# Putting the first mixture of experts' answers back after the expert loop, with the second router's bias row moved out of the front

## What was changed

The tasks `rn`, `rb` and `rb_copy` (the second router's bias row) leave the front's list, from which the order and the fill products are made; their VectorE part moves into `prepare(0)`, their matmuls behind the gate and up products of expert 4, the copy behind VectorE's work of expert 5. Gate and up get two PSUM banks each. The down product has weights and data swapped, so that the answer comes out transposed (features on partitions) and is stored by sequence, expert and slot in `yT`. Nothing is put back inside the loop. After it, eight transposes turn `yT` per sequence into `yb`, ScalarE and VectorE copy half of it each, and eight products (one per sequence, 128 slots x 64 rows) scatter it, which VectorE adds half by half. The gated choice `selT` is made by four transposes ahead of the loop instead of eight in it, from one GpSimd product instead of two. Four groups of three dense bf16 products stand in the tail, and three ahead of the loop are gone.

```diff
-    add("rn", 0, 0, "DVE", 1.15, ("rest_in", 0, 0), ("neg_bias", 0, 0))
-    add("rb", 0, 0, "PE", 0.6, ("rn", 0, 0), ("y", LAYERS - 1, 0))
-    add("rb_copy", 0, 0, "DVE", 0.17, ("rb", 0, 0))
...
-        selg = early_kd[:, 0:E0 * P].rearrange("p (e t g c) -> p e t g c", t=TILES, g=2, c=CAP)
-        rn_b = early_kd[:, E0 * P:E0 * P + P]
-        yn = g[:, P:P + 2 * D].rearrange("p (k d) -> p k d", d=D)
+        selg = early_kd[:, 0:TE * CAP].rearrange("p (k c) -> p k c", c=CAP)
+        rn_b = sb("rn_b", [P, P])
...
-        selT = kT[:].rearrange("p u (e q) -> p (u e) q", q=P)
+        selT, yT = of(floor), kT[:].rearrange("p u (b e c) -> p (u b) e c", e=E0, c=CAP)
         xe = sig[:].rearrange("p k (e b c) -> p (k e) b c", b=B, c=CAP)
         silu, h0 = [of(run), of(decay)], [xc[:], a2[:]]
+        yb = [of(loga).rearrange("p (b d) -> p b d", d=D), of(h).rearrange("p (b d) -> p b d", d=D)]
...
-        bank_g, bank_u, bank_n = bank_c[0], bank_c[1], bank_y
-        put = [wide_x[:, 0, 0:D], wide_x[:, 1, 0:D], wide_w[:, 0, 0:D], wide_w[:, 1, 0:D]]
-        spread = [bank_g, bank_u]
+        bank_g, bank_u, bank_n, bank_t = [bank_c[0], bank_y[0]], [bank_c[1], bank_y[1]], bank_x, [bank_w, bank_f]
+        spread = [bank_g[0], bank_u[0]]
...
-            keep_warm(3, bank_f)
-
-            def turn_choices(k):
-
-                pe.wait_ge(selg_ready, 2)
-                for e in range(4 * k, 4 * k + 4):
-                    last = nc.tensor.transpose(bank_n[1][:, (e % 4) * P:(e % 4 + 1) * P], selg[:, e, :, :, :].rearrange("p t g c -> p (t g c)"),
-                                               chip.ident[:])
-                last.then_inc(selT_ps, 1)
+            pe.wait_ge(selg_ready, 1)
+            for t in range(TILES):
+                last = nc.tensor.transpose(bank_w[:, t * P:(t + 1) * P],
+                                           selg[:, t * E0:(t + 1) * E0, :].rearrange("p e c -> p (e c)"), chip.ident[:])
+            last.then_inc(selT_ps, 1)
 
             def answer(e):
 
                 pe.wait_ge(h0_ready, e + 1)
-                if e == 1:
-                    pe.wait_ge(selT_sb, 2)
-                elif e >= 2:
-                    pe.wait_ge(yn_sb, e - 1)
+                if e >= 2:
+                    pe.wait_ge(yT_sb, e - 1)
                 for n in range(M):
-                    last = nc.tensor.matmul(bank_n[e % 2][:, 0:D], h0[e % 2][:, n * COLS:(n + 1) * COLS],
-                                            chip.down0[:, e * M + n, :], start=(n == 0), stop=(n == M - 1))
-                last.then_inc(yn_ps, 1)
-
-            def put_back(e):
-
-                if e == 0:
-                    pe.wait_ge(selT_sb, 1)
-                elif e == 4:
-                    pe.wait_ge(selT_sb, 2)
-                pe.wait_ge(yn_sb, e + 1)
-                for t in range(TILES):
-                    strip = slice(32 * t, 32 * t + 32)
-                    last = nc.tensor.matmul(put[t], selT[strip, e, :], yn[strip, e % 2, :], start=(e == 0), stop=(e == E0 - 1))
-                last.then_inc(put_ps, 1)
+                    last = nc.tensor.matmul(bank_n[e % 2][:, 0:COLS], chip.down0[:, e * M + n, :],
+                                            h0[e % 2][:, n * COLS:(n + 1) * COLS], start=(n == 0), stop=(n == M - 1))
+                last.then_inc(yT_ps, 1)
 
             pe.wait_ge(chip.ffn0_in, 16 * 3)
             pe.wait_ge(xe_sa, 1)
             pe.wait_ge(xe_sd, 1)
             for e in range(E0):
+                if e >= 2:
+                    pe.wait_ge(h0_ready, e - 1)
                 tokens = xe[:, e, :, :].rearrange("p b c -> p (b c)")
-                for w, dst, free in ((chip.gate0, bank_g, silu_ready), (chip.up0, bank_u, h0_ready)):
-                    if e:
-                        pe.wait_ge(free, e)
+                for w, dst in ((chip.gate0, bank_g[e % 2]), (chip.up0, bank_u[e % 2])):
                     for n in range(M):
                         last = nc.tensor.matmul(dst[:, n * COLS:(n + 1) * COLS], w[:, e, n * P:(n + 1) * P], tokens,
                                                 start=True, stop=True)
                     last.then_inc(gu_ps, 1)
-                if e == 1:
-                    pe.wait_ge(selT_sb, 1)
-                if e < 2:
-                    turn_choices(e)
+                if e == 4:
+                    pe.wait_ge(rn_ready, 1)
+                    pe.wait_ge(chip.bias_in, 16 * (2 * TPH + 1))
+                    nc.tensor.matmul(bank_f[:, 0:E1], rn_b[:], chip.weight("router1"), start=True, stop=False)
+                    nc.tensor.matmul(bank_f[:, 0:E1], chip.ones[:], chip.rb_row[:], start=False, stop=True).then_inc(rb_ps, 1)
                 if e:
                     answer(e - 1)
-                if e >= 2:
-                    put_back(e - 2)
+            keep_warm(3, bank_w)
             answer(E0 - 1)
-            put_back(E0 - 2)
-            put_back(E0 - 1)
+
+            keep_warm(3, bank_w)
+            pe.wait_ge(yT_sb, E0)
+            pe.wait_ge(rb_done, 1)
+            for q in range(2):
+                for n in range(4):
+                    last = nc.tensor.transpose(bank_t[q][:, n * D:(n + 1) * D],
+                                               yT[:, 4 * q + n, :, :].rearrange("p e c -> p (e c)"), chip.ident[:])
+                last.then_inc(yb_ps, 1)
+            keep_warm(3, bank_y[0][:])
+            for u in both:
+                pe.wait_ge((yb_sa, yb_sd)[u], 1)
+                for t in tiles_of(u):
+                    for g in range(2):
+                        b = 2 * t + g
+                        last = nc.tensor.matmul(spread[u][S * g:S * g + S, (t - TPH * u) * D:(t - TPH * u + 1) * D],
+                                                selT[:, b * S:(b + 1) * S], yb[u][:, b - HB * u, :], start=True, stop=True)
+                last.then_inc(put_ps, 1)
+            keep_warm(3, bank_y[0][:])
...
+            act.wait_ge(selT_ps, 1)
+            nc.scalar.activation(selT, bank_w, ACT.Identity).then_inc(selT_sb, 1)
+
             def copy_answers(e):
-                act.wait_ge(yn_ps, e + 1)
-                if e >= 2:
-                    act.wait_ge(put_ps, e - 1)
-                nc.scalar.activation(yn[:, e % 2, :], bank_n[e % 2][:, 0:D], ACT.Identity).then_inc(yn_sb, 1)
+                act.wait_ge(yT_ps, e + 1)
+                nc.scalar.activation(yT[:, :, e, :], bank_n[e % 2][:, 0:COLS].rearrange("p (b c) -> p b c", c=CAP),
+                                     ACT.Identity).then_inc(yT_sb, 1)
 
             for e in range(E0):
                 act.wait_ge(gu_ps, 2 * e + 1)
                 if e >= 2:
                     act.wait_ge(h0_ready, e - 1)
-                nc.scalar.activation(silu[e % 2], bank_g[:], ACT.Silu).then_inc(silu_ready, 1)
-                if e < 2:
-                    act.wait_ge(selT_ps, e + 1)
-                    nc.scalar.activation(selT[:, 4 * e:4 * e + 4, :].rearrange("p e q -> p (e q)"), bank_n[1][:], ACT.Identity).then_inc(selT_sb, 1)
+                nc.scalar.activation(silu[e % 2], bank_g[e % 2][:], ACT.Silu).then_inc(silu_ready, 1)
                 if e:
                     copy_answers(e - 1)
             copy_answers(E0 - 1)
+            act.wait_ge(yb_ps, 1)
+            nc.scalar.activation(yb[0].rearrange("p b d -> p (b d)"), bank_t[0][:], ACT.Identity).then_inc(yb_sa, 1)
...
-            for g in range(2):
-                half = slice(S * g, S * g + S)
-                nc.gpsimd.tensor_tensor(
-                    selg[half, :, :, g, :].rearrange("p e t c -> p t e c"), sel[half].rearrange("p (t e) c -> p t e c", e=E0),
-                    chip.aff[half, 0:TE].rearrange("p (t e) -> p t e", e=E0).unsqueeze(3).broadcast_to([S, TILES, E0, CAP]),
-                    ALU.mult).then_inc(selg_ready, 1)
-                pool.wait_ge(selg_ready, g + 1)
+            nc.gpsimd.tensor_tensor(selg, sel, chip.aff[:, 0:TE].unsqueeze(2).broadcast_to([P, TE, CAP]), ALU.mult).then_inc(selg_ready, 1)
...
             def prepare(k):
 
                 if k == 0:
+                    nc.vector.tensor_scalar(chip.rw[:], chip.weight("router1"), chip.weight("rn_g"), None, ALU.mult)
+                    nc.vector.tensor_scalar(rn_b[:], chip.ones[:], chip.weight("rn_b"), None, ALU.mult).then_inc(rn_ready, 1)
...
-                    dve.wait_ge(yn_ps, e - 1)
-                nc.vector.tensor_tensor(h0[e % 2], silu[e % 2], bank_u[:], ALU.mult).then_inc(h0_ready, 1)
+                    dve.wait_ge(yT_ps, e - 1)
+                nc.vector.tensor_tensor(h0[e % 2], silu[e % 2], bank_u[e % 2][:], ALU.mult).then_inc(h0_ready, 1)
...
+                if e == 5:
+                    dve.wait_ge(rb_ps, 1)
+                    nc.vector.tensor_copy(chip.rb[:], bank_f[:, 0:E1]).then_inc(rb_done, 1)
+            dve.wait_ge(yb_ps, 2)
+            nc.vector.tensor_copy(yb[1].rearrange("p b d -> p (b d)"), bank_t[1][:]).then_inc(yb_sd, 1)
+            for u in both:
+                dve.wait_ge(put_ps, u + 1)
```

(19 more changed lines are left out.)

## The program it belongs to

```python
x = x + L0_xattn(layernorm(x), ctx)                 # attention over 128 context rows
x = x + L0_attn(layernorm(x))                       # 3 gated recurrent layers
x = x + L0_ffn(layernorm(x))                        # the block of this change
x = x + L1_xattn(ctx, ctx, layernorm(x), mask)      # 16 heads
x = x + L1_attn(layernorm(x))                       # convolution and state space scan
x = x + L1_ffn(layernorm(x))                        # 8 experts, top 2

def L0_ffn(x, gate_w, w_gate, w_up, w_down):        # x: (B, S=64, D=128), E=8
    k = S // E * 2                                  # 16 rows per expert and sequence
    affinity = softmax(einsum('bsd,ed->bse', x, gate_w), -1).transpose(0, 2, 1)
    gating, idx = top_k(affinity, k)
    x_in = x[bidx, idx]                             # (B, E, 16, D)
    h = silu(einsum('bekd,eid->beki', x_in, w_gate)) * einsum('bekd,eid->beki', x_in, w_up)
    x_e = einsum('beki,edi->bekd', h, w_down)
    return zeros_like(x).at[bidx, idx].add(gating[..., None] * x_e)

# L1_ffn's router: layernorm(x, rn_g, rn_b) @ router_w + router_b
```

## Baseline

| | |
|---|---|
| median of 3 runs | 224.65 us (224.39 to 226.26) |
| profiled execution: its time; span of core 2, the slowest | 224.4 us; 222.7 us |
| spans of cores 0 to 7 | 219.5, 221.0, 222.7, 220.9, 221.0, 222.5, 222.4, 219.9 us |
| mean granted TensorE clock, cores 0 to 7 | 0.998, 0.992, 0.992, 0.992, 0.992, 0.992, 0.992, 0.997 |
| busy on core 2 | TensorE 90%, VectorE 63%, ScalarE 54%, GpSimd 17% |
| expert loop on core 2: first gate matmul (L655) to end of last addition (L1050) | 76.33 to 104.68 us |
| first TensorE instruction of the back (L1299), core 2 | 106.35 us |
| last put-back matmul's end to first energy matmul (L1336), core 2 | 103.85 to 112.54 us |
| the same on core 0 | 102.01 to 109.42 us |

### Its profile

The page is one execution under the profiler, slowest core; times in us unless marked ns, Lnnn a source line. Parts: engine busy times, 40 slices in busy tenths (PEclk is TensorE's granted clock), DMA queues, the critical chain, the costliest instruction groups (busy, mean ns, idle before and its releaser), DMA issues.

```text
span 222.7 us, 4303 instructions; the slowest of 8 cores (219.5 to 222.7 us)
## 1 busy us (share of the span) xinstructions
PE 200.2 (90%) x1564; PEld 145.1 (65%) x1564; DVE 139.3 (63%) x423; ACT 119.5 (54%) x315; POOL 36.8 (17%) x78
## 2 busy tenths in 40 slices
PE   6789889897998999996899999886899999999993
PEld 6444534343543699995333446664599999999993
DVE  1438888979767268832547667768888454743412
ACT  2251595959614152221259777752687545776450
POOL 8304000000020799400300000306100001000000
PEclk9999999999999999999699999999999999999999
DMA  6999999920000000000000000000000000000000
GB/s 138 255 330 338 331 321 343 327 114 0 3 1 0 1 3 0 3 0 0 3 1 0 3 3 1 3 0 0 0 3 0 4 1 0 3 24 3 0 0 24
DMA packets 2922, 14.39 MB, mean 65 GB/s; under 512 B 324, under 2 KB 1622, under 8 KB 2134
## 3 DMA queue, kind: packets, MB, share of 16 engines
q1 hardware_dynamic: 2486, 13.87, 19.2%
q10 hardware_dynamic: 416, 0.26, 0.7%
HBM read 13.86 MB, written 0.26 MB: 63 GB/s over the span
## 4 chain that ended last, share of the span: by engine, by line
PE 43%; DVE 4%; ACT 3%; issue 1%; POOL 0%; DVEq 0%
PE d_bk L1483 13%; PE d_bk L1346 4%; PE d_bk L1465 3%; PE d_bk L1466 3%; PE d_bk L1467 3%; PE d_bk L1336 3%; PE d_bk L1414 3%; PE d_bk L1299 2%; PE d_bk L1358 1%; PE d_bk L1330 1%; ACT d_probT L1512 1%; DVE d_probT L1642 1%; ACT d_prob L1505 1%; PE d_bk L1426 1%; PE d_bk L1397 1%
## 5 line engine op out<-in xcount | busy, mean ns | idle before, releaser
L1571 ACT ACTIVATE d_h<-d_bk,c_w 128x256 f32<-128x256 f32 x64 | 25.1, 475 | 17.4 <-PE d_bk L1467 17.4
L1483 PE MATMUL d_bk<-c_w,d_h 128*128 128x128 f32 x256 | 31.1, 275 | 0.0
L1483 PEld LDWEIGHTS d_bk<-c_w,d_h 128*128 128x128 f32 x256 | 30.0, 192 | 0.1
L504 PE MATMUL b_w<-b_warm 128*128 128x512 bf16 x118 | 29.9, 379 | 0.0
L1728 DVE SCALAR_TENSOR_TENSOR c_x<-d_bk,d_comb,c_x 128x128 f32<-128x128 f32 x32 | 9.8, 347 | 15.6 <-PE d_bk L1483 15.6
L1465 PE MATMUL d_bk<-d_fT_hi,c_w_hi 128*128 128x256 f32 x64 | 19.5, 304 | 0.0
L1505 ACT ACTIVATE d_prob<-d_bk,d_negtop 128x128 f32<-128x128 f32 x64 | 17.9, 384 | 2.0 <-PE d_bk L1346 1.6
L504 PEld LDWEIGHTS b_w<-b_warm 128*128 128x128 bf16 x118 | 11.5, 98 | 10.6 <-issue 0.3
L1466 PE MATMUL d_bk<-d_fT_lo,c_w_hi 128*128 128x256 f32 x64 | 17.9, 279 | 0.0
L1467 PE MATMUL d_bk<-d_fT_hi,c_w_lo 128*128 128x256 f32 x64 | 17.9, 279 | 0.0
L1636 DVE TENSOR_REDUCE d_negtop<-d_bk 128x4 f32<-128x512 f32 x16 | 10.6, 686 | 9.2 <-PE d_bk L1336 9.2
(11 more groups left out here) (278 smaller groups left out, 429.3 us busy)
## 6 DMA issues: line engine op xcount, KB each, us to landing
c_w<-ffn_w SPq DMA_DIRECT2D x2, 2048.0 KB, 20.6
c_gate<-ffn_gate SPq DMA_DIRECT2D x1, 2048.0 KB, 29.0
c_up<-ffn_up SPq DMA_DIRECT2D x1, 2048.0 KB, 34.4
c_down<-ffn_down SPq DMA_DIRECT2D x1, 2048.0 KB, 39.8
c_w<-pack SPq DMA_DIRECT2D x1, 1224.0 KB, 12.0
c_w<-pack SPq DMA_DIRECT2D x1, 594.0 KB, 9.9
c_ctx_t<-ctxT SPq DMA_DIRECT2D x2, 256.0 KB, 5.8
c_ctx_n<-ctx SPq DMA_DIRECT2D x1, 512.0 KB, 7.3
```

What stands on the lines that cost most here:

```text
L504: nc.tensor.matmul(bank_f, warm[:, 0:P], warm[:], start=True, stop=True)
L1483: last = nc.tensor.matmul(answer_bank(i, t), h[:, i % 2, m, t * P:(t + 1) * P], chip.w2[:, e * M + m, :], start=(m == 0), stop=(m == M - 1))
L1571: nc.scalar.activation(h[:, i % 2, m, :], pair(bank_h[m // 2])[:, m % 2, :], ACT.Gelu, bias=chip.weight("b1")[:, e * M + m:e * M + m + 1]) ...
```

## Forecast, written ahead of the run

TensorE was taken to bound the expert loop's steady part, with VectorE binding in the middle once putting back left the loop. Gains of 0.9 + 0.3 + 1.3 = 2.5 us led to a forecast of 222.3 us, range 220.9 to 224.3 us.

## On the chip

Run time went up by 7.7%.

The changed kernel's record is 242.42 us (240.78 to 242.86, four timed runs) against 224.67 us (224.39 to 226.26) for the kernel before: 1.077 times, interval 1.070 to 1.083. In some executions of these kernels two or more cores have a lower granted TensorE clock through most of the program; all six executions on record of the changed kernel were of that kind and the figure is theirs, while all four of the kernel before with which it was compared lay between 224.39 and 226.26 us, three of them from the measurement shown ahead of the prediction.

A forecast was written before the change was run, and what follows sets the result against it.

The forecast's parts named there:

- the fall to 0.50 after idle time: After loop and tail, TensorE idles 2.49 us, then runs at 0.50 of its clock; holding the clock is worth 1.3 us.
- 225.2 us for a slower kernel: Total if the clock still falls, the serial tail costs 3.5 us and the reordered front gains nothing.
- The front: Ahead of the loop: without the bias row's two VectorE operations directly before the convolution, about 0.3 us gained.
- Loop and tail: First expert matmul to last addition: 3.1 us gained in the loop, most given back by the tail, 0.9 us net.
- The last down product: End of the expert loop: it starts at about 98.7 us instead of 101.83 us, 3.1 us gained.
- 4.7 to 5.5 us assumed: Tail from the last down product through transposes, dense products and scatters to the last addition, ending at 103.4 to 104.2 us.
- the 0.9 us assumed: Mid-loop, TensorE still waits near 0.9 us for VectorE's preparations before the fifth expert's product, which ends near 91.7 us.
- Holding the clock over the barrier: Behind the tail: dense products shorten TensorE's idle time by about 0.8 us; holding the clock is worth 1.3 us.
- The forecast way to a slower kernel: The clock still falls, or falls earlier in the tail's waits; serial tail costs 3.5 us, front gains nothing: 225.2 us.
- the chance of slower: Whole kernel slower by over 1%: 0.05, against 0.52 for faster by over 1% and 0.43 for within 1%.

## Afterwards

### Why the prediction was wrong

Forecast were 222.3 us, in a range of 220.9 to 224.3 us; recorded were 242.42 us. Low, below, is an execution in which at least two cores have a mean granted clock under 0.90.

**The step that failed was that TensorE would have its full clock except behind the barrier.** The only clock effect in the sum was the fall to 0.50 after idle time. In the recorded executions four to eight cores had a mean clock near 0.86. The trace of one of them shows how: four cores went from 1.00 to 0.81 at about 79 us, within the expert loop and with TensorE 100% busy, and did not come back to 1.00 before the end. The slowest took 239.1 us, where the longest core of a later execution at full clock took 220.0 us. Of these 19.1 us, 3.7 are in the loop and its tail (32.49 against 28.80 us) and 17.9 in the back, against 115.1 us for a core at full clock there; 2.45 go the other way, as the slow core had reached the loop earlier (73.65 against 76.10 us). A part of the 17.9 us is a stretch of about 7 us at 0.50 from 159 us on: two cores of the same execution that had such a stretch and otherwise 1.00 took 117.4 us for the back, 2.3 us more than 115.1. The rest, an estimated 15.6 us, is the 0.81. That clock of 0.81 is the main cause of the measured outcome.

**That the change sets this clock off is not borne out.** Unaltered, on two chips, the changed kernel took 221.89 and 221.95 us, inside the forecast range and 0.983 and 0.985 of the kernel before with low executions left out, and was low in 1 of 12 executions; the kernel before was low in 8 of 38 on the same two, at 236 to 238 us. On a third chip, where only variants ran beside it, the kernel before was low in 10 of 19. With the changed loop and the front as before 1 of 4 was low, with the down product's operands put back 1 of 5, with dense bf16 products between the experts 1 of 10, and with the putting back taken out of the old loop 3 of 10. None of these shares is above that of the kernel before in the same turns. The recorded difference of 7.7% therefore compares executions at 0.81 with executions at full clock. Why all six of the first measurement were low, and none of the four of the kernel before with which they were compared, stays open: it was not met again in 12. Which chip that was is not on record, so that the change does set off the lower clock on that chip is not ruled out. Open too is why a low execution costs the changed kernel more (241 to 243 us) than the kernel before (236 to 238 us), or than itself with only the down product's operands (234.89 us) or only the front's tasks (235.53 us) put back, one low execution each; no trace shows any of these others in that state.

**The terms of the sum, read where no core is low, were near.** The longest core of each profile is compared, 222.7 us before and 220.0 us after, 2.7 us in all. The forecast of 222.3 us is itself 0.15 us above what its terms give (224.65 less 2.5 us is 222.15), and its 225.2 us for a slower kernel likewise (224.65 less 3.1 and plus 3.5 us is 225.05).

- The front was to give 0.3 us by the two VectorE operations of the bias row. From the norm to the convolution the cores needed 1.07 instead of 1.39 us, and with the operations put back 1.39 us again: 0.3 us. That the loop of the longest core began only 0.2 us earlier (76.10 instead of 76.33 us) is because this core reached the norm 0.1 us later.
- Loop and tail were to give 0.9 us. From the loop's first matmul to the last addition, 28.35 us became 26.83 us: 1.5 us. The last down product began 22.1 us into the loop (forecast 22.4 us), and the tail took 4.7 us from there on, at the short end of the 4.7 to 5.5 us assumed. TensorE waited only 0.3 us for VectorE in the middle, not the 0.9 us assumed; but three dense products ahead of the last down product took 0.65 us and the bias row's matmuls 0.37 us, and the forecast had a price for neither, so that the loop came out so near was in part luck. Behind the last addition 0.3 us were lost again: from the loop's first matmul to the back's first, 30.02 us became 28.80 us, 1.2 us.
- Holding the clock over the barrier was to give 1.3 us: the back took 115.1 instead of 116.4 us, 1.25 us. With the twelve dense products removed, five of eight cores fell to 0.50 there again. What the sum did not separate is that these products cost 1.0 us of the tail (27.80 instead of 28.80 us from the loop to the back): without them the kernel took 221.7 us, with them 221.9 us. They pay for themselves and no more.

The forecast way to a slower kernel (the clock falls in the tail, 225.2 us) was not what happened; at 0.05 the chance of slower left out the lower clock altogether, and nothing in the range stood for it.

### What to carry to other kernels

Look at the span and clock of each core before the median: when cores of one execution differ by 19 us on the same instructions, a time ratio compares clocks, not kernels, and the changed kernel must be repeated in turns with the old one, on another chip if need be. Variants that come out well do not name a culprit until the unaltered kernel has been run beside them. Dense filler in a tail is a price paid for the clock behind it: measure the kernel without it too, for here 1.0 us of filler bought back about as much.

### What was not expected of the hardware

- A granted clock of 0.81 set in with TensorE fully busy, and in the one trace that shows it did not rise to 1.00 again. Mean clocks near 0.86, always on pairs of neighbouring cores, occurred in executions of six of the seven kernels that ran (all but the changed one without its dense products, which had 4 executions), on each of the three chips of the experiments and in the first measurement.
- The fall to 0.50 can come before the idle time ends and last about 7 us, against 3 to 4 us in the kernel before: with the putting back of seven experts left out of the old loop, the clock of one core was at 0.50 from about 103 to 110 us and again from about 154 to 161 us. Its back took 119.2 us (104.92 to 224.1) against 115.1 us of a core without a fall; about 2.0 us of the difference are the first fall, where the shorter one cost the kernel before 1.25 us.
- The same fall also occurs later in the back, on some cores of most of these kernels. One core of the changed kernel that began its loop at 73.31 us, 2.8 us before the longest core, had these stretches and a span of 219.5 us all the same, 0.5 us less than that core's: its back took 117.4 instead of 115.1 us. TensorE had been busy for 1.21 and then 0.96 of 2 us in the two stretches before; but the longest core was as idle (0.85 and 1.25 of 2 us from 150 to 154 us) and kept its clock:

```profile
150.00:152.00 2.00, 1.88 (x6) 1.60 (x6) 0.95 (x4) 0.64 (x2) 0.00 (x1) 0.50 0.00 0
152.00:154.00 2.00, 1.41 (x4) 1.06 (x4) 1.62 (x8) 0.28 (x1) 0.15 (x1) 0.50 0.00 0
```
